# The rounded tile kept as fp32r with its sign turned, in a token tower kernel (embedding with LoRA, attention projection, fp8 block-quantised FFN)

## The diff under test

The tile q is written as fp32r where it was bf16, and the factor by which VectorE makes v is 448 where it was -448, so that v, `lifted`, q and the turned result's operand have the other sign. TensorE turns q by multiplying with `neg_ident_r`, the negative fp32r identity that the kernel has already for another purpose, where it used the bf16 identity `ident_b`. That identity, its memset and its affine_select go away, and the waits on the constants count one less. The matmuls stay four to a tile, with 128 moving columns each.

```diff
@@ -63,7 +63,6 @@
 
         ident = sb("ident", [P, P])
         neg_ident_r = sb("neg_ident_r", [P, P], F32R)
-        ident_b = sb("ident_b", [P, P], BF16)
         minus_half = sb("minus_half", [P, 2])
         of_tile = sb("of_tile", [P, 2])
         minus_low = sb("minus_low", [P, 2])
@@ -119,7 +118,7 @@
         power = sb("power", [P, D])
         raster = sb("raster", [P, D], BF16)
         lifted = sb("lifted", [P, D])
-        q = [sb(f"q{u}", [P, D], BF16) for u in range(2)]
+        q = [sb(f"q{u}", [P, D], F32R) for u in range(2)]
         xscale = [sb(f"xscale{u}", [P, 2]) for u in range(2)]
         q_t = [sb(f"q_t{u}", [P, KC, P], F32R) for u in range(2)]
         junk = sb("junk", [P, D], BF16)
@@ -208,18 +207,14 @@
         @block.gpsimd
         def _(pool):
             pool.memset(ident[:], 0.0).then_inc(zeroed, 1)
-            pool.memset(ident_b[:], 0.0).then_inc(zeroed, 1)
             pool.wait_ge(zeroed, 1)
             pool.affine_select(out=neg_ident_r[:], in_=ident[:], compare_op=ALU.not_equal, fill=-1.0, base=0,
                                pattern=[[-1, P]], channel_multiplier=1).then_inc(neg_ready, 1)
             pool.wait_ge(neg_ready, 1)
             pool.affine_select(out=ident[:], in_=ident[:], compare_op=ALU.not_equal, fill=1.0, base=0,
                                pattern=[[-1, P]], channel_multiplier=1).then_inc(consts_ready, 1)
-            pool.wait_ge(zeroed, 2)
-            pool.affine_select(out=ident_b[:], in_=ident_b[:], compare_op=ALU.not_equal, fill=1.0, base=0,
-                               pattern=[[-1, P]], channel_multiplier=1).then_inc(consts_ready, 1)
             pool.memset(minus_half[:], -0.5).then_inc(consts_ready, 1)
-            pool.wait_ge(consts_ready, 3)
+            pool.wait_ge(consts_ready, 2)
             pool.wait_ge(ids_ready, 1)
 
             def step(i):
@@ -370,7 +365,7 @@
 
         @block.tensor
         def _(pe):
-            pe.wait_ge(consts_ready, 2)
+            pe.wait_ge(consts_ready, 1)
 
             def turn(w, o, c):
                 return pe.transpose(turn_ps[c][:, o * P:(o + 1) * P], w[:, o, c * P:(c + 1) * P], ident[:])
@@ -414,7 +409,7 @@
                     wait(pe, qt_ready, t)
                     for c in range(KC):
                         cs = slice(c * P, (c + 1) * P)
-                        last = pe.matmul(qt_ps[:, cs], q[t % 2][:, cs], ident_b[:], start=True, stop=True)
+                        last = pe.matmul(qt_ps[:, cs], q[t % 2][:, cs], neg_ident_r[:], start=True, stop=True)
                     last.then_inc(qt_turned, 1)
                 t = i + 2
                 if exists(t):
@@ -562,7 +557,7 @@
                     wait(dve, binv_ready, t + 1)
 
                     wait(dve, lifted_ready, t)
-                    dve.scalar_tensor_tensor(out=blocks(v[:]), in0=blocks(cen[t % 2][:]), scalar=-FP8_MAX,
+                    dve.scalar_tensor_tensor(out=blocks(v[:]), in0=blocks(cen[t % 2][:]), scalar=FP8_MAX,
                                              in1=binv[:].unsqueeze(2).to_broadcast([P, KC, P]),
                                              op0=ALU.mult, op1=ALU.mult).then_inc(v_ready, 1)
                     wait(dve, v_ready, t + 1)
```

## The computation

```python
def _quant_dequant(x_flat):                      # blocks of 128 elements
    xb = x_flat.reshape(-1, 128)
    s = jnp.max(jnp.abs(xb), axis=1, keepdims=True) / 448.0
    q = (xb / s).astype(jnp.float8_e4m3fn)
    return (q.astype(jnp.float32) * s).reshape(x_flat.shape)

h = embed_weight[x] + einsum('bsr,rd->bsd', lora_A[x], lora_B) * 2.0     # x: 16 x 512 ids, D = 512
h = h + einsum('bsi,oi->bso', _layernorm(h), W + delta_W)
h = h + _quant_dequant(_layernorm(h)) @ _quant_dequant(weight).T
```

## Baseline

| | |
|---|---|
| time, median of 3 runs | 424.07 us (423.51 to 424.66) |
| profiled execution | 423.76 us, span 421.9 us |
| PE busy | 390.9 us, 93% of the span |
| weight loads (PEld) busy | 308.0 us, 73% |
| VectorE (DVE) busy | 372.9 us, 88% |
| ScalarE (ACT) busy | 333.0 us, 79% |
| GpSimd (POOL) busy | 347.6 us, 82% |
| TensorE clock granted, mean | 0.98 |

### Its profile

How to read it: one execution, slowest core, us unless ns; L and a number is a source line. 1 busy time by engine, 2 the same in 40 slices (tenths; PEclk the granted TensorE clock), 3 DMA queues, 4 the chain that set the end, 5 groups by cost and what they waited for, 6 DMA issues and landing times.

```text
span 421.9 us, 7720 instructions
## 1 busy us (share of the span) xinstructions
PE 390.9 (93%) x1984; PEld 308.0 (73%) x1984; DVE 372.9 (88%) x977; ACT 333.0 (79%) x722; POOL 347.6 (82%) x365
## 2 busy tenths in 40 slices
PE   0376999999999999999999999999999999999974
PEld 0355777777787777877778777777778777787752
DVE  4766899999999999999999999999999999999884
ACT  3866888888888888888888888888888888888862
POOL 6436689998899988998899988999899988897561
PEclk9969999999999999999999999999999999999988
DMA  8601132332333322332333323333232323332111
GB/s 224 206 26 29 26 101 77 103 92 86 101 78 103 93 86 95 84 98 84 101 86 93 99 81 101 78 102 93 87 103 76 102 84 96 96 83 76 50 50 75
DMA packets 18435, 38.02 MB, mean 90 GB/s; under 512 B 3416, under 2 KB 4440, under 8 KB 18392
## 3 DMA queue, kind: packets, MB, share of 16 engines
q0 software_dynamic: 7168, 17.31, 17.5%
q1 hardware_dynamic: 11088, 19.96, 12.5%
q10 hardware_dynamic: 136, 0.26, 0.3%
HBM read 20.74 MB, written 16.78 MB: 89 GB/s over the span
## 4 chain that ended last, share of the span: by engine, by line
PE 88%; DVE 5%; DMA 2%; SPq 1%; issue 1%; ACT 1%; POOL 1%; DVEq 0%; POOLq 0%
PE y_ps L381 41%; PE ffn_ps L386 14%; PE ffn_ps L388 13%; PE ht_ps L405 7%; PE lora_ps L426 4%; PE qt_ps L417 4%; PE ht_ps L433 3%; DMA wd_in<-in_L_attn_delta_W_dram 2%; PE lora_ps L454 1%; SPq L200 1%; DVE h L530 1%; PE ffn_ps L376 1%; DVE h L534 1%; DVE h L604 0%; DVE bmax L546 0%
## 5 line engine op out<-in xcount | busy, mean ns | idle before, releaser
L386 PE MATMUL ffn_ps<-wf_hi,q_t 128*128 128x512 f32 x256 | 102.6, 401 | 1.4 <-ACT q_t L334 1.4
L388 PE MATMUL ffn_ps<-wf_lo,q_t 128*128 128x512 f32 x256 | 102.0, 398 | 0.0
L238 POOL DMA_INDIRECT base<-_L_tok_embed_weight_dram,ids x64 | 66.4, 1037 | 19.4 <-issue 19.3
L345 ACT ACTIVATE ffn_ps<-ffn_ps,ratio 128x512 f32<-128x512 f32 x128 | 79.0, 660 | 3.2 <-PE ffn_ps L388 3.2
L339 ACT ACTIVATE lo_t<-ht_ps 128x512 fp32r<-128x512 f32 x64 | 38.4, 600 | 51.9 <-PE ht_ps L433 51.9
L263 POOL TENSOR_TENSOR q<-lifted,raster 128x512 bf16<-128x512 f32 x64 | 74.9, 1171 | 5.0
L259 POOL TENSOR_TENSOR lifted<-v,raster 128x512 f32<-128x512 f32 x64 | 74.2, 1159 | 3.8 <-DVE raster L585 3.7
L231 POOL DMA_INDIRECT a_rows<-in_L_tok_lora_A_dram,ids x64 | 66.6, 1041 | 12.7 <-issue 9.5
L381 PE MATMUL y_ps<-wa_lo,hi_t 128*128 128x512 f32 x256 | 75.6, 417 | 0.0
L381 PE MATMUL y_ps<-wa_hi,hi_t 128*128 128x512 f32 x256 | 73.7, 410 | 1.1 <-DVE h L595 1.1
L254 POOL TENSOR_TENSOR rstd<-var,minus_half 128x2 f32<-128x2 f32 (+1 forms) x67 | 53.2, 794 | 23.1 <-DVE var L558 22.4
(11 more groups left out here) (71 smaller groups left out, 692.4 us busy)
## 6 DMA issues: line engine op xcount, KB each, us to landing
out<-h SPq DMA_DIRECT2D x64, 256.0 KB, 2.0
wf_in<-in_L_ffn_weight_dram SPq DMA_DIRECT2D x4, 256.0 KB, 5.7
wa_in<-in_L_attn_W_dram SPq DMA_DIRECT2D x4, 256.0 KB, 6.8
wd_in<-in_L_attn_delta_W_dram SPq DMA_DIRECT2D x4, 256.0 KB, 8.5
a_rows<-in_L_tok_lora_A_dram,ids POOLq DMA_INDIRECT x64, 3.1
base<-_L_tok_embed_weight_dram,ids POOLq DMA_INDIRECT x64, 3.8
lora_b<-in_L_tok_lora_B_dram ACTq DMA_DIRECT2D x1, 256.0 KB
ids_raw<-in_x_dram SPq DMA_DIRECT2D x1, 32.0 KB, 1.8
```

The lines of the kernel that those rows point to most:

```text
L238: pool.indirect_dma_start(base[t % 4][:], None, embed, bass.IndirectOffsetOnAxis(ap=ids[:, t:t + 1], axis=0))\
L345: act.activation(ffn_ps[t % 2][s][:], ffn_ps[t % 2][s][:], ACT.Copy, scale=ratio[t % 2][:, s:s + 1])\
L386: pe.matmul(ffn_ps[t % 2][s][:], q_t[t % 2][:, b, :], wf_hi[:, b, :], start=not last, stop=False, skip_group_check=True)
L388: return pe.matmul(ffn_ps[t % 2][s][:], q_t[t % 2][:, b, :], wf_lo[:, b, :], start=False, stop=last, skip_group_check=True)
```

## Measured

Change in run time: +2.4%.

The changed kernel takes 434.04 us (433.74 to 434.22, 4 runs), the kernel before 423.8 us on the same chip: a ratio of 1.0242, 95% interval 1.0227 to 1.0257. It is 10.2 us slower, 0.16 us for each of the 64 tiles.

What follows compares the result with a forecast made beforehand. TensorE was taken to bound the kernel; q's turn adds 0.33 to 0.69 us per tile, less some 0.05 us, so 18 to 41 us over 64 tiles. Leaning to about 35 us gave 459 us, range 439 to 468 us.

Steps and rivals of the forecast that it cites:

- That the turn lies on the path, and GpSimd's and VectorE's passes are neutral: q's four matmuls are in TensorE's chain in each of 64 steps; VectorE's and GpSimd's passes keep their length, 1171 ns for q's.
- The few tenths of a microsecond that the missing identity might save: GpSimd's identity set-up ahead of the pipeline goes away, worth a few tenths of a microsecond at most.
- The lower bound of the turn, 3 x 0.19 = 0.57 us: On TensorE, q's four fp32r loads run back to back at 0.19 us, one hidden behind the attention pass ahead: 0.57 us.
- The upper bound, 4 x 0.233 = 0.93 us: On TensorE, each narrow fp32r matmul of q's turn holds the array like a wide one, 0.233 us: four cost 0.93 us.
- the upper half of the interval: Of 18 to 41 us added over 64 tiles, the forecast leaned high, to about 35 us, since loads and matmuls both slow.
- The LoRA matmul behind the turn, said to give back 0.05 us: On TensorE behind q's turn, the LoRA matmul of 0.29 us returns to its usual pitch, saving some 0.05 us per tile.
- The strongest way to the other side: Loads pulled ahead so well that q's turn costs no more; only full hiding leaves 424 us; within 0.3%: chance 0.03.
- the price of h's turn: The fp32 turn of h, loads of 139 ns, costs 0.44 us for four matmuls; at that price, 13 us longer.

## Looking back

### Why the prediction was wrong

The prediction said rightly that the kernel gets slower and where, but put the loss at more than three times its size: it gave 459 us, with 439 to 468 us as its range, and the kernel takes 434.04 us, up from 423.8 us.

**The main cause.** TensorE bounds the kernel before and after, and the turn of q, its transposition by four matmuls, stands on TensorE's path in every one of the 64 tiles. In fp32r the stationary block of q can be loaded once each 0.107 us. The matmul that uses it streams only 128 columns, 53 ns at the granted clock of 1.00 (2.4 GHz), so the array waits for loads: the turn goes from 0.24 to 0.40 us, and 0.16 x 64 = 10.2 us, as much as was measured. That the two agree so exactly is in part luck: the attention's third pass grew as well, by 0.02 us in a step (1.5 us) and for a cause that stays open, and the LoRA matmul and the kernel's start and end gave about as much back. Three runs show that it is the load. With 256 columns in three of the four matmuls, over the same loads, the kernel took 434.87 us; with 64 columns in each it took 434.39 us; with fp32r still written, but q loaded as bf16 from the upper halves against a bf16 identity, it took 425.49 us. Nor is it a fixed price of each fp32r matmul: the LoRA matmul behind the turn, of 512 columns, took 0.28 us behind a matmul of 128 columns and 0.31 us behind one of 64, where 0.23 us is usual, which is what a load of 0.107 us gives where the short matmul ahead hides only part of it. The price of one more fp32r matmul with its load, measured by doing the turn twice, is 0.107 us; of one more in bf16, 0.057 us.

**That the turn lies on the path, and GpSimd's and VectorE's passes are neutral.** Right. GpSimd's pass that writes q took 1171 ns before and after, VectorE's that makes v 693 and 692 ns, and with the sign turned and everything in bf16 the kernel took 423.7 us, the time before. The few tenths of a microsecond that the missing identity might save weren't measured apart.

**The lower bound of the turn, 3 x 0.19 = 0.57 us.** This is the step that failed. It took the recorded length of a weight load, 189 ns, as the distance from one load to the next. The loads overlap in the record: in the changed kernel they are 190 ns long and start 0.11 us apart. With 0.107 us in its place, three exposed loads and the first matmul's 0.06 us give 0.38 us, where 0.40 us was measured; over the 0.24 us of before that is 0.14 us for a tile, and about 433 us. The Trainium skill, "TensorE: Matmul & The Clock Gate", section "LDWEIGHTS (loading the stationary operand)", puts a load at its columns divided by 1.2, in ns, which is 107 ns for 128 columns; the 0.107 us measured here agrees. The Trainium skill, on the same page, section "Weight-path perf modes — Fast Weight Load (FWL) and DoubleRow", says that the quicker load is used for 128 weights of a type that is not fp32, packed or strided; the 0.057 us for a bf16 matmul with its load, and the turn of 0.24 us with a stride of 4 bytes, agree.

**The upper bound, 4 x 0.233 = 0.93 us.** It supposed that a narrow fp32r matmul may hold the array as long as one of 512 columns. It doesn't: the second matmul of the turn starts 0.06 us after the first, and three matmuls of 256 columns in place of 128 lengthened the turn by 0.02 us. With the lower bound already too high, leaning to the upper half of the interval made the miss larger.

**The LoRA matmul behind the turn, said to give back 0.05 us.** It gave back 0.01 us: 0.29 us before, 0.28 us after, where 0.23 us is usual for 512 columns. The load ahead of it is exposed in both kernels, because the matmul in front of it has 128 columns in both.

**The strongest way to the other side.** It named full hiding of the loads, and beside it the price of h's turn: four fp32 matmuls with loads of 139 ns recorded and 0.44 us in the chain, which it turned into 13 us. That was the nearest row, and the outcome of 10.2 us lay close to it; the prediction quoted it and set it aside. The turn of q in the kernel before warned more sharply. Its weight loads and its matmuls:

```profile
203.62 0.23 PEld L417 LDWEIGHTS qt_ps<-ident_b,q 128*128 128x128 bf16 x4 [0.27 <-issue]
203.62 0.40 PE L417 MATMUL qt_ps<-ident_b,q 128*128 128x128 bf16 x4
```

Four loads, recorded as 98 ns each, are done in 0.23 us, and three of 98 ns end to end would be 0.29 us, more than the 0.24 us of the whole turn. So recorded load times couldn't be added up, and the trace of before said so.

### What to carry to other kernels

In these runs the price of a short matmul is the distance between the starts of its weight loads, or the streaming of its columns, whichever is longer. Read both from the starts in a run of equal instructions, not from their recorded lengths, which overlap. So a transposition by matmul with 128 moving columns should take its stationary operand in bf16 where the values allow it: here that is 0.057 us for a block against 0.107 us. And when a row of the same shape and nearly the same type stands in the trace, its price belongs in the middle of the range, not among the exceptions.

### What the runs showed that was not expected

- Columns are free up to the load: beside an fp32r load each 0.107 us, a matmul may stream 64, 128 or 256 columns and the kernel takes nearly the same time (434.39, 434.04 and 434.87 us).
- Where the upper 16 bits hold the whole value, as in q, bf16 weights can be loaded out of an fp32r tile with a stride of 4 bytes, at the packed load's 98 ns.
- In the record, fp32r loads run ahead of their matmul by 0.23 us under a wide one, while the first bf16 load of a turn starts with its matmul (both at 203.62 us in the kernel before) after 0.27 us in which nothing was loaded. The bf16 turn still costs 0.24 us for four.
- The four wide matmuls of the attention's third pass don't always take the same: 0.91 us before, 0.93 us in the changed kernel, 0.91 us again with the fp32r turn done twice. What sets this was not found.
